# Graph network on one core: the last three units in another order, the last pairs' steps closer, the order checks on VectorE, the first 16 tiles gathered ahead of the path choice

**Trace summary.** The page is one execution under the profiler, slowest core; times in us unless marked ns, Lnnn a source line. Parts: engine busy times, 40 slices in busy tenths (PEclk is TensorE's granted clock), DMA queues, the critical chain, the costliest instruction groups (busy, mean ns, idle before and its releaser), DMA issues.

```text
span 1098.5 us, 16334 instructions
## 1 busy us (share of the span) xinstructions
PE 943.4 (86%) x5504; PEld 704.5 (64%) x5504; DVE 523.9 (48%) x1657; ACT 272.5 (25%) x612; POOL 795.4 (72%) x856
## 2 busy tenths in 40 slices
PE   0769899899997899999999888799999789978657
PEld 0437677677766677888888665456766566655435
DVE  7656666667724113223323336775655656322121
ACT  6121221213011022333325441121211211112223
POOL 7577777777773777777777777777777777777770
PEclk9989999999999899999999996999999999999898
DMA  8564636553444565674744465333333733333431
GB/s 265 166 186 136 214 114 216 149 181 113 115 119 146 167 193 164 185 217 143 225 125 132 126 201 155 104 116 105 112 115 102 225 115 107 112 113 104 125 110 34
DMA packets 96830, 160.75 MB, mean 146 GB/s; under 512 B 15527, under 2 KB 70502, under 8 KB 96615
## 3 DMA queue, kind: packets, MB, share of 16 engines
q0 software_dynamic: 38592, 105.43, 33.1%
q1 hardware_dynamic: 58151, 54.21, 15.8%
HBM read 132.44 MB, written 27.14 MB: 145 GB/s over the span
## 4 chain that ended last, share of the span: by engine, by line
PE 78%; DVE 10%; issue 8%; ACT 2%; DVEq 2%; POOL 1%; ACTq 0%; POOLq 0%
PE dense_ps L1906 29%; PE build_ps L1856 14%; PE quad_ps L1627 8%; PE window_ps L1640 4%; PE ps_a L1740 2%; PE ps_a L1690 2%; DVE part L1184 2%; PE ps_a L1724 2%; PE ps_c L1724 2%; PE ps_b L1740 2%; PE ps_c L1713 2%; PE ps_c L1740 2%; PE ps_b L1713 2%; PE ps_a L1750 1%; DVE keyed L1171 1%
## 5 line engine op out<-in xcount | busy, mean ns | idle before, releaser
L799 POOL DMA_INDIRECT rows<-table_messages,msg_idx x332 | 321.7, 969 | 102.6 <-issue 98.4
L799 POOL DMA_INDIRECT rows<-table_mid,src_idx x236 | 225.5, 955 | 88.5 <-issue 70.1
L799 POOL DMA_INDIRECT rows<-table_hidden,src_idx x236 | 226.5, 960 | 79.8 <-issue 77.9
L1906 PE MATMUL dense_ps<-part,front 128*128 128x256 f32 (+1 forms) x1000 | 225.6, 373 | 2.9 <-issue 2.0
L1184 DVE TENSOR_TENSOR part<-build_ps,part 128x300 f32 (+1 forms) x292 | 132.2, 453 | 188.2 <-PE build_ps L1856 166.4
L1856 PE MATMUL build_ps<-keyed,lo_hot 128*128 128x300 f32 (+1 forms) x584 | 199.1, 449 | 18.4 <-DVE part L1184 11.6
L1906 PEld LDWEIGHTS dense_ps<-part,front 128*128 128x128 f32 x1000 | 186.4, 192 | 30.9 <-issue 12.0
L1036 DVE TENSOR_TENSOR acc<-window_ps,acc 128x192 f32 x102 | 36.0, 353 | 295.5 <-PE window_ps L1640 295.1
L1627 PE MATMUL quad_ps<-rows,sel 128*32 128x256 f32 x1608 | 134.3, 402 | 48.1 <-issue 42.8
L1856 PEld LDWEIGHTS build_ps<-keyed,lo_hot 128*128 128x128 f32 x584 | 106.1, 202 | 76.4 <-issue 39.7
L1906 PE MATMUL dense_ps<-part,back 128*128 128x216 f32 (+1 forms) x600 | 130.9, 370 | 3.0 <-DVE acc L1204 3.0
(11 more groups left out here) (259 smaller groups left out, 941.7 us busy)
## 6 DMA issues: line engine op xcount, KB each, us to landing
kept_parts<-part SPq DMA_DIRECT2D x4, 2700.0 KB, 12.5
part<-kept_parts SPq DMA_DIRECT2D x20, 540.0 KB, 6.9
table_messages<-out_rows SPq DMA_DIRECT2D x21, 256.0 KB
rows<-table_messages,msg_idx POOLq DMA_INDIRECT x332
rows<-table_hidden,src_idx POOLq DMA_INDIRECT x236
rows<-table_mid,src_idx POOLq DMA_INDIRECT x236
front<-x SPq DMA_DIRECT2D x5, 640.0 KB, 7.5
table_hidden<-back SPq DMA_DIRECT2D x5, 640.0 KB, 3.3
```

What stands on the lines that cost most here:

```text
L799: pool.indirect_dma_start(rows[:, slot, s, :], None, source[:, :], bass.IndirectOffsetOnAxis(ap=index, axis=0))\
L1906: last = nc.tensor.matmul(dense_ps[:, k * WINDOW:k * WINDOW + w], table_rows[:, c, k * P:(k + 1) * P], parts[own.place][:, c, 0:w], start= ...
```

**Old kernel.**

- median of 3 runs: 1098.27 us (1095.87 to 1098.72)
- profiled execution, its own time / span: 1100.35 us / 1098.5 us
- mean granted TensorE clock: 0.961 of full
- busy: PE 86%, PEld 64%, POOL 72%, DVE 48%, ACT 25%
- chain that ended last: PE 78%, DVE 10%, issue 8%, ACT 2%

**Computes.**

```python
# x: 3125 x 256 nodes, 50000 edges sorted by dst (src, dst, edge_type in {0, 1}, weight)
h = relu(layernorm(x))
x = x + A(A(h @ W1) @ W2)            # A: msg = table[src] * weight, segment_sum over dst
h = relu(layernorm(x))
m_r = relu(relu(h @ Wr.T + br) @ Wr.T + br)          # r = 0, 1, for every source
agg = segment_sum(where(rel == r, m_r[src]), dst)
i, f, g, o = split(agg @ W_ih.T + b_ih + b_hh, 4)
c = sigmoid(i) * tanh(g);  hn = sigmoid(o) * tanh(c)
y = relu(relu(hn @ W1.T + b1) @ W2.T + b2) @ W3.T + b3
out = x + y
```

**Change tried.** The comparisons that make the flags move from Pool (whose values went through 16 matmuls) to VectorE, which reduces each list to one maximum or minimum, compares it, and sums 23 flags to one column; TensorE sums that column over the partitions. Pool issues the gathers of the first four quads (16 tiles) before it reads the path value. VectorE scales one chunk each of the third and fourth groups that ScalarE scaled before (`SHARES`). In the third propagation the units at the last three places are now 40, 41, 39, so the short unit 41 (64 rows) is multiplied in quad 80 and unit 39 in quads 81 and 82. The last two entries of the pair order become chunk 21 alone (at quad 80) and the pair 19, 20 (last); the steps of pair 18/24 and of chunk 21 are packed closer (`STEPS`), and stage 3 now stands ahead of the unit's copy and add.

```diff
-SHARES = (0, 0, 0, 0, 2)
+SHARES = (0, 0, 1, 1, 2)
+TAIL_UNITS = {39: 40, 40: 41, 41: 39}
+TAIL_QUADS = {80: (40, 0), 81: (41, 0), 82: (41, 1)}
-STARTS[2].update({69: 22, 77: 18, 81: 19, 88: 20})
+STARTS[2].update({69: 22, 77: 18, 80: 21, 88: 19})
+STEPS = {18: (0, 1, 2, 3, 3, 4), 21: (0, 1, 1, 2, 2, 3)}
...
+        def unit_at(p, q):
+            return TAIL_QUADS.get(q, (q // 2, q % 2)) if p == 2 else (q // 2, q % 2)
+        def unit_of(p, n):
+            return TAIL_UNITS.get(n, n) if p == 2 else n
...
         def pair_of(c):
-            return {18: (18, CHUNKS - 1), 19: (19,)}.get(c, (c, c + 1))
+            return {18: (18, CHUNKS - 1), 21: (21,)}.get(c, (c, c + 1))
...
         def at(p, q, stage):
-            c = STARTS[p].get(q - stage)
-            return [] if c is None else [(ORDER[p].index(c), c)]
+            return [(ORDER[p].index(c), c) for start, c in STARTS[p].items() if start + step(p, c, stage) == q]
+        def step(p, c, stage):
+            return STEPS[c][stage] if p == 2 and c in STEPS else stage
...
-            for n, (tile, limit, op) in enumerate(limits):
-                nc.gpsimd.tensor_scalar(flags[:, n:n + 1], starts[:, tile:tile + 1], float(limit), None, op)\
-                    .then_inc(excess_step, 1)
...
-                nc.gpsimd.tensor_scalar(over, of, float(-bound), 0.0, ALU.add, ALU.max).then_inc(excess_step, 1)
-            for under in (steps, far):
-                nc.gpsimd.tensor_scalar(under[:, :], under[:, :], -1.0, 0.0, ALU.mult, ALU.max).then_inc(excess_step, 1)
...
+            pool.wait_ge(edges_in, 48)
+            table_complete(0)
+            for q in range(SLOTS):
+                gather_quad(0, q)
             disordered = path(pool)
             with pool.If(disordered == 0):
-                pool.wait_ge(edges_in, 48)
                 for p in range(PROPS):
-                    table_complete(p)
+                    if p > 0:
+                        table_complete(p)
...
-                    for q in range(PASS_QUADS[p]):
+                    for q in range(SLOTS if p == 0 else 0, PASS_QUADS[p]):
...
+            def order_flags():
...
+                for n, (tile, limit, op) in enumerate(limits, 9):
+                    nc.vector.tensor_scalar(flags[:, n:n + 1], starts[:, tile:tile + 1], float(limit), None, op)\
+                        .then_inc(flag_step, 1)
...
+                dve.wait_ge(check_step, CHECKS)
+                for n, (of, reduce, limit, op) in enumerate(bounds):
+                    nc.vector.tensor_reduce(flags[:, n:n + 1], of, AX_X, reduce).then_inc(flag_step, 1)
+                dve.wait_ge(flag_step, len(limits) + len(bounds))
+                for n, (of, reduce, limit, op) in enumerate(bounds):
+                    nc.vector.tensor_scalar(flags[:, n:n + 1], flags[:, n:n + 1], limit, None, op).then_inc(flag_step, 1)
+                dve.wait_ge(flag_step, len(limits) + 2 * len(bounds))
+                nc.vector.tensor_reduce(flag_sum[:, :], flags[:, :], AX_X, ALU.add).then_inc(flags_ready, 1)
+            dve.wait_ge(starts_copied, 1)
+            order_flags()
             spread_keys()
             dve.wait_ge(disorder_summed, 1)
-            nc.vector.tensor_reduce(excess_sum[:, :], ps_b[0][:, 0:TILES], AX_X, ALU.max).then_inc(flags_ready, 1)
-            dve.wait_ge(flags_ready, 1)
-            nc.vector.tensor_copy(disorder[:, :], excess_sum[:, :]).then_inc(path_ready, 1)
+            nc.vector.tensor_copy(disorder[:, :], ps_b[0][:, 0:1]).then_inc(path_ready, 1)
...
# PE
-            pe.wait_ge(excess_step, EXCESSES)
-            terms = [term[:, :] for term in (excess, steps, excess_place, excess_narrow, unit_gap, far, flags)]
-            terms.append(excess_late[:].rearrange("p a n -> p (a n)"))
-            for n, term in enumerate(terms):
-                last = nc.tensor.matmul(ps_b[0][:, 0:term.shape[1]], ones[:, :], term, start=(n == 0),
-                                        stop=(n == len(terms) - 1))
+            pe.wait_ge(flags_ready, 1)
+            nc.tensor.matmul(ps_b[0][:, 0:1], ones[:, :], flag_sum[:, :], start=True, stop=True)\
+                .then_inc(disorder_summed, 1)
...
+                if p == 2 and c == BOTH[2]:
+                    pe.wait_ge(added, FIRST_UNIT[p] + PASS_UNITS[p] - 1)
...
# PE, last_chunks of the third propagation (a: last but one, b: last)
-                    gate_product(a, c, 2)
                     complete(2, d)
                     gate_product(b, d, 0)
                     gate_product(b, d, 1)
-                    mlp_first(a, c)
+                    mlp_third(a, c)
                     gate_product(b, d, 2)
-                    mlp_second(a, c)
-                    mlp_third(a, c)
                     mlp_first(b, d)
                     mlp_second(b, d)
                     mlp_third(b, d)
# VectorE, the same place
-                    cell_state(a, c)
-                    lstm_out(a, c)
                     output_bias(b, d)
                     cell_state(b, d)
                     result(a, c)
                     lstm_out(b, d)
                     result(b, d)
```

More of the change, by code:

```diff
@@ L61 @@
 AHEAD = 4
-LIMITS = 13
-EXCESSES = LIMITS + 9
+LIMITS = 14
+CHECKS = 12
 PARTS = 2
@@ L112 @@
 UNITS = COLS // BLOCK
+TAIL_UNITS = {39: 40, 40: 41, 41: 39}
+SHORT_UNIT = 41
+TAIL_QUADS = {80: (40, 0), 81: (41, 0), 82: (41, 1)}
 BOTH = (14, 14, 21)
@@ L126 @@
          {24: 7, 23: 8, 22: 8, 21: 9, 20: 9, 19: 10, 18: 11, 17: 11, 16: 12, 15: 12, 14: 12},
-         {18: 16, 20: 16, 22: 16})
+         {18: 16, 19: 16, 21: 16, 22: 16})
 LATE_SLOT = 5
@@ L224, in build @@
         first_root = sb("first_root", [P, 1])
-        flags = sb("flags", [P, LIMITS])
+        flags = sb("flags", [P, LIMITS + 9])
         disorder = sb("disorder", [P, 1], I32)
@@ L281, in build @@
                 starts = sb("starts", [P, COLS])
[L282 to L286, removed]
+                flag_sum = sb("flag_sum", [P, 1])
                 seq_i = sb("seq_i", [P, TILES + 1], I32)
@@ L330, in build @@
         spread_step, unit_starts_ready = sem("spread_step"), sem("unit_starts_ready")
-        starts_ready, starts_copied, check_step, excess_step, flags_ready, disorder_summed, path_ready = (
-            sem("starts_ready"), sem("starts_copied"), sem("check_step"), sem("excess_step"), sem("flags_ready"),
+        starts_ready, starts_copied, check_step, flag_step, flags_ready, disorder_summed, path_ready = (
+            sem("starts_ready"), sem("starts_copied"), sem("check_step"), sem("flag_step"), sem("flags_ready"),
             sem("disorder_summed"), sem("path_ready"))
@@ L382, in path @@
             return nc.values_load(disorder[0:1, 0:1], engines=[eng.engine], min_val=0, max_val=1 << 24,
-                                  skip_runtime_bounds_check_because="a sum of excesses, never negative")
+                                  skip_runtime_bounds_check_because="a count of flags, never negative")
         def settle(eng):
@@ L397, in tiles_of, with unit_rows, unit_column @@
         def tiles_of(p, q):
-            u, h = q // 2, q % 2
-            if h == 0 and q == PASS_QUADS[p] - 1:
+            n, h = unit_at(p, q)
+            u = unit_of(p, n)
+            if unit_rows(p, n) < P:
                 return [(u * BLOCK + 2 * s + n, s, n == 0, n == 1) for n in range(2) for s in range(QUAD // 2)]
             return [(u * BLOCK + 2 * s + h, s, h == 0, h == 1) for s in range(QUAD)]
-        def unit_done(p, q):
[L407 to L415, removed]
+        def unit_at(p, q):
+            return TAIL_QUADS.get(q, (q // 2, q % 2)) if p == 2 else (q // 2, q % 2)
+        def unit_of(p, n):
+            return TAIL_UNITS.get(n, n) if p == 2 else n
+        def unit_rows(p, n):
+            return P // 2 if (unit_of(p, n) + 1) * 2 > PASS_QUADS[p] else P
+        def unit_done(p, q):
+            n, h = unit_at(p, q)
+            return [n] if h == 1 or unit_rows(p, n) < P else []
+        def unit_column(p, n):
+            return UNITS if p < 2 and unit_rows(p, n) < P else unit_of(p, n)
         def landed(p, q):
@@ L714, in _ @@
                 .then_inc(steps_ready, 1)
-            grouped, gapped = 7, 12
+            grouped = 7
             pool.wait_ge(starts_copied, 1)
@@ L814, in _ @@
             with pool.Else():
+                for slot in range(SLOTS):
+                    pool.wait_ge(gathered[slot], 16 * QUAD)
                 for p in range(PROPS):
@@ L912, in split_sources @@
                 dve.wait_ge(split_ready, 2)
+            def order_flags():
+                t = [first_tile(g) for g in range(GROUPS_BUILT)]
+                w = GROUP_WINDOW
+                limits = (((PASS_UNITS[2] - 1) * BLOCK, (BOTH[2] + 1) * P - WIDE, ALU.is_gt),
+                          (TAIL_UNITS[PASS_UNITS[2] - 1] * BLOCK, BOTH[2] * P - WIDE, ALU.is_gt),
+                          (t[0], 14 * P, ALU.is_lt), (t[0], (BOTH[0] + 1) * P - 1, ALU.is_gt),
```

(61 more changed lines are left out.)

**Forecast.** The prediction took Pool's indirect gathers, one every 1.25 us, to pace the kernel. From 1098.3 us it subtracted 4 us at the head and 6.3 us at the tail: 1088.0 us, range 1084.5 to 1092.5 us.

**After the run.** New time over old: 0.993, so faster.

| | before | after |
|---|---|---|
| median | 1098.49 us (6 runs, 1095.87 to 1102.79) | 1090.22 us (6 runs, 1088.47 to 1093.10) |
| ratio of the runs | | 0.993, 95% interval 0.9912 to 0.9948 |
| profiled execution, span | 1098.5 us | 1088.2 us |
| mean granted TensorE clock | 0.961 | 0.961 |

The kernel is faster by about 0.7%, 8.3 us by the medians. The two profiled executions lie 10.3 us apart; runs of one kernel scatter over 4 to 7 us, so the medians measure the change and the traces show where it lies.

A forecast was written before the change was run, and what follows sets the result against it.

The forecast's parts named there:

- the gathers pace the kernel: Whole kernel: Pool issues one indirect gather every 1.25 us; 783 of 804 waited only for their own issue.
- TensorE's busy stretch: Late first propagation, where TensorE is the limit: most of the about 5 us shift survives it, counted as 4 us.
- When the path value comes: Head: 33 VectorE operations cost about 6 us, check matmuls shrink to about 0.6 us; path value about 2 us sooner.
- What the early gathers bring: Head: 16 gathers start at about 28.7 us, ahead of the path value, putting the stream about 5 us early.
- feared stop of 1.7 us: Head: reading the path value costs Pool about 1.7 us between the 16th and 17th gather.
- the shift is carried to the end: Later propagations: the gather-paced passes carry the 4 us gained at the start to the end.
- The end: Tail: last quad starts about 1.9 us after its gather, 5 us; output product no longer waits, 1.4 us; together about 6.3 us.
- The way to lose: Path value 6 us later, last window add waits 5 us behind the single chunk: about 1102 us; chance of slower 0.02.

The follow-up runs named there:

- new end alone: Kernel before with only the third propagation's new order of units, pairs and steps; checks stay on Pool: median 1096.25 us against 1099.61 us, ratio 0.9964.
- new start alone: The change with the old end: checks on VectorE, its scaled chunks and 16 early gathers; median 1096.78 us against 1099.61 us, ratio 0.9981.

**Why the prediction was right, and where its steps missed.**

The forecast was 1088.0 us, 10.3 us under the kernel before: 4 us from an earlier start of the gathers and 6.3 us from a shorter end. The measured median is 1090.22 us, inside the range of 1084.5 to 1092.5 us. The direction was right, and both places were right. The main cause of the measured gain is a shorter end: from the last gather's issue to the end the change's trace has 19.9 us against 27.8 us. With the new end alone the kernel took 0.9964 of the time before (0.9946 to 0.9981), with the new start alone 0.9981 (0.9960 to 1.0002). Of the single steps several missed, and their misses cancelled: the two profiled executions differ by 10.3 us, just the forecast (the medians by 8.3 us), but the last gather is 2.4 us sooner and not 4, and the end 7.9 us shorter and not 6.3. That the sum fits is luck.

**That the gathers pace the kernel** was right. The profile's chain puts 78% on TensorE, but before the change the second and third propagations' gathers take 719 us, of which the steps above 1.3 us add only 11 us to an even step of 1.251 us. The second propagation started 7.6 us sooner when the first gather came 7.9 us sooner. TensorE's busy stretch ate almost nothing, where the prediction had let it take 1 us of 5.

**When the path value comes** was mis-sized. The prediction gave VectorE about 6 us for its 33 comparisons and reductions, and 2 us as the gain of the path value. They took 3.6 us: 14 one-column comparisons take 0.93 us together, 0.07 us each, although one such operation shows 0.14 us in the trace of before, since their records overlap. The price per operation should have been read from the distance of starts and not from the duration of one. The path value came 7.0 us sooner (26.58 against 33.58 us). 1.7 us of that come from the very first operations on VectorE, which the change does not name (last section). They also bring the table sooner: its last store is issued by 23.2 us and not by 25.4 us, so the first gather came at 27.5 us where 28.7 us was forecast.

**What the early gathers bring.** The prediction took the shift of the gathers from the 16 that start ahead of the path value, since that value seemed late. It is not late: with the checks on VectorE and all gathers behind the path value, the first one comes at 28.35 us and not at 27.52 us, and the second propagation starts 1.6 us later. So beside the moved checks the early gathers add about 1 us at the start. Whether they would carry the shift alone, with the checks left on Pool, as the prediction reckoned, was not measured; before the change Pool's checks ended at 27.2 us, so its trace does not speak against it. The feared stop of 1.7 us for reading the path value did not show: from the first to the seventeenth gather it is 21.04 us after and 20.68 us before.

**That the shift is carried to the end** is the step that failed. The prediction held the gathers' step at 1.25 us, and it rose from 1.251 to 1.258 us. That is 0.6% of one operation, but 804 of them stand in a row: from the second propagation's start to the last gather the change's trace has 727.1 us against 721.9 us, 5.2 us given back of the 7.6. The longer step makes 4 us of that. The rest is scatter: over the same stretch the other two traces with the old start have 724.3 and 725.9 us, the others with the new start 726.3 to 729.1 us, and what the steps above 1.3 us add varies between 11 and 15 us with no link to the start. The slow step showed in all four profiled executions of kernels with the new start and the short Pool program, also in the change profiled twice and in the one without early gathers, and in none of the three with the old start. With 22 small operations given back to Pool ahead of the gathers it fell to 1.254 us, a little over half of the way, and the same stretch took 723.7 us. So it goes with the program, and most likely with what Pool's program holds, since that edit touched nothing else; the mechanism is not settled. Code placement was not tried by itself.

**The end** was right in its parts and too small by 1.6 us. The first gate product of the last pair came 5.6 us sooner against the last gather (5 forecast), and its output product another 1.3 us sooner (1.4 forecast). The missing 0.9 us lie behind it. The reason that the prediction gave for the 5 us was only half of it: it had the order of the steps keep the last quad waiting and left TensorE's clock out. Before the change TensorE had nothing to do from 1063.5 to 1068.5 us, and from 1067.1 to 1077.3 us its granted clock was 0.50, that is 1.2 of 2.4 GHz. The same matmul group took 2.08 us in the old end, first line, and 1.13 us in the new one, second line:

```profile
1069.58 2.08 PE L1750 MATMUL ps_a<-gate_o,w_sb 128*128 128x256 f32 x4
```

```profile
1062.17 1.13 PE L1767 MATMUL ps_a<-gate_o,w_sb 128*128 128x256 f32 x4
```

With that gap filled by nine matmuls nobody reads, the clock stayed at 1.00 and the stretch behind the last gather fell from 27.8 to 23.8 us; the new order brings it to 19.9 us:

| from, to | before | gap filled | after |
|---|---|---|---|
| last gather, last pair's first gate product | 11.1 us | 7.9 us | 5.4 us |
| to its output product | 8.2 us | 8.2 us | 6.9 us |
| to the end | 8.6 us | 7.8 us | 7.6 us |

The clock thus gives 3.2 us in the first row and 0.8 us in the last, nearly all of the 0.9 us that the forecast lacked: behind the old end's output product the clock had fallen a second time, from 1091.0 to 1094.4 us. The order gives the rest, 3.9 us. The new order does both, since the closer steps of the last pairs lie in the gap: in the change's trace the clock is 1.00 in these stretches.

```profile
1060.00:1066.00 6.00, 4.10 (x24) 2.70 (x25) 1.50 (x4) 2.13 (x5) 4.48 (x6) 1.00 0.35 102
1066.00:1071.00 5.00, 4.16 (x32) 2.71 (x30) 1.17 (x3) 1.83 (x7) 2.62 (x3) 1.00 0.45 125
1071.00:1075.00 4.00, 3.52 (x24) 2.68 (x25) 1.38 (x3) 1.47 (x5) 0.00 (x0) 1.00 0.06 22
```

(Columns: stretch, length, busy us and count of PE, PEld, DVE, ACT, POOL, granted clock, DMA share, GB/s.) The split is of one trace each, and the clock's share varies. With the new start and the old end the last gather stood 25.6 and 25.5 us from the end in two executions, and there the clock was at 0.50 for 6.8 us and not for 10.2 us. The old end before the change, then with the new start:

```profile
1067.10:1077.30 10.20, 8.01 (x32) 5.35 (x34) 0.36 (x1) 1.33 (x3) 3.65 (x4) 0.50 0.22 64
```

```profile
1064.70:1071.50 6.80, 3.81 (x17) 2.67 (x17) 0.00 (x0) 0.86 (x2) 4.77 (x5) 0.50 0.33 96
```

Against the 23.8 us of the filled gap the fallen clock thus cost the old end 4.0 us in one execution and 1.8 us in the other two. Which of the end's own edits (the units' order, the closer steps, the order within the last pairs) gives how much of the 3.9 us was not separated.

The Trainium skill, page "TensorE: Matmul & The Clock Gate", section "Part 1: The HAM clock gate", says that the array's clock is gated to half after TensorE has idled and opened again when it is busy. The trace agrees, with 0.50 behind the idle stretch and 1.00 with it filled.

**The way to lose** that the prediction named, a path value 6 us later on a serial VectorE and a last window add held up behind the single chunk's steps, did not happen. The add ends at 1073.67 us, 5.4 us after the last gather's issue, and the single chunk's output product was ready at 1071.88 us, 0.6 us ahead of the start of the product that the add waits for. In the order of these lines:

```profile
1071.45 0.43 DVE L1116 TENSOR_TENSOR gate_o<-gate_o,gate_g 128x256 f32<-128x256 f32 x1 [1.07 <-ACT gate_o L1493]
...
1072.49 0.69 PE L1657 MATMUL window_ps<-spread,spread_rows 128*128 128x96 f32 x4
...
1073.31 0.36 DVE L1063 TENSOR_TENSOR acc<-window_ps,acc 128x192 f32 x1 [1.43 <-PE window_ps L1657]
```

**What to carry to other kernels.**

Where one engine issues hundreds of equal operations in a row, its step is a term of the sum: compare the mean step of both kernels before a shift at the start is carried to the end. Look at the granted clock behind each idle stretch of TensorE near the end; work moved into the gap can pay twice, once by its own time and once by the clock of what follows (here 1.8 to 4.0 us of the old end). Price a chain of small VectorE operations by the distance of their starts.

**What the hardware showed that I had not expected.**

The step of Pool's gathers depends on the program at the level of 7 ns in 1.251 us, 0.6%, in executions that repeat it (1.258 and 1.259 us for the changed kernel on two occasions). With 22 cheap comparisons ahead of the gathers it was 1.254 us. The longer part is in the gather's busy time, as the 0.30 us before each gather are the same in all eight traces.

VectorE's first cast, from an integer row to float, starts at 1.67 us, 0.35 us ahead of Pool's memset of the large accumulator. In all kernels with the old start it took 6.37 or 6.38 us and ended just behind the memset; in all with the new start it took 0.56 or 0.57 us, and the second, small cast was held instead. The first chunk statistics, which do not wait for that second cast, ran 1.7 us sooner. Before:

```profile
1.67 6.37 DVE L861 CAST row_f<-row_i 128x300 f32<-128x300 int32 x1 [1.67 <-POOL lane_i L693]
...
2.02 5.85 POOL L697 MEMSET acc<- 128x6912 f32 x1
...
8.13 1.72 DVE L833 BATCH_NORM_STATS2 bn<-front 128x6 f32<-128x256 f32 x5
```

After:

```profile
1.67 0.56 DVE L853 CAST row_f<-row_i 128x300 f32<-128x300 int32 x1 [1.67 <-POOL lane_i L708]
...
2.02 6.02 POOL L712 MEMSET acc<- 128x6912 f32 x1
...
2.16 5.91 DVE L854 CAST final_cols<-final_i 128x24 f32<-128x24 int32 x1
...
5.38 2.70 DVE L825 BATCH_NORM_STATS2 bn<-front 128x6 f32<-128x256 f32 x5
```

The Trainium skill, page "GPSIMD Engine Reference", section "Specifications", says that GpSimd's SBUF interfaces are shared with VectorE, with contention for some of VectorE's instructions. The traces agree in that one cast ended within 0.2 us of the memset in every kernel. Why the first cast slips ahead in one program and not in the other is open.
